# Delta-net preparation: part of a 31-tap FIR filter moved from TensorE to VectorE, with a new order of the halves

## What was changed

Of the 31 taps the seven oldest (j = 0 to 6) go to VectorE: it accumulates them for the whole sequence in a new SBUF tile `acc`, one 1024-column instruction per tap, after the masks of the attention blocks and ahead of the solve. TensorE keeps 24 taps, six per lane where it had eight (seven in the last lane). The sum after the join is no longer copied to `L` by ScalarE; VectorE adds `acc` to it and writes `L`. `lanes` gets a buffer for each half. In TensorE's order the first FIR half of sequence t-1 comes ahead of the second half's join of sequence t-2 (except in slot 8). In ScalarE's order k's Silu and Square come ahead of the copy of the lanes and of v's first tap.

```diff
--- before.py
+++ after.py
@@ -701,7 +701,8 @@
 CONV = 4
 SHORT, LONG = 3, 31
 LANES = 4
-LANE_TAPS = (LONG + LANES - 1) // LANES
+LANE_TAPS = 6
+DVE_TAPS = LONG - LANES * LANE_TAPS
 HC = CS // 2
 PAIR = CS * CS + CS
 VROW = DH + S
@@ -742,15 +743,16 @@
         prod = sb("prod", [D, 2, (HC - 1) * (HC - 1)])
         corner = sb("corner", [D, 2, NC_, CS])
         flipped, blocks = sb("flipped", [D, NC_, CS]), sb("blocks", [D, NC_, CS])
-        lanes = sb("lanes", [D, LANES, T])
+        acc = sb("acc", [D, S])
+        lanes = sb("lanes", [D, 2, LANES, T])
         p_z = [ps(f"p_z{e}", [D, S]) for e in range(2)]
         p_f = ps("p_f", [D, LANES, T])
         s_w, s_ready = sem("c_weights"), sem("c_ready")
         s_proj, s_first, s_conv, s_silu, s_beta = (sem("c_" + n) for n in ("proj", "first", "conv", "silu", "beta"))
         s_sq, s_sum, s_ln, s_rs = (sem("c_" + n) for n in ("sq", "sum", "ln", "rs"))
         s_kn, s_qn, s_kb, s_vb, s_kt = (sem("c_" + n) for n in ("kn", "qn", "kb", "vb", "kt"))
-        s_att, s_masked, s_fir, s_lanes, s_joined, s_long = (
-            sem("c_" + n) for n in ("att", "masked", "fir", "lanes", "joined", "long"))
+        s_oldest, s_att, s_masked, s_fir, s_lanes, s_joined, s_long = (
+            sem("c_" + n) for n in ("oldest", "att", "masked", "fir", "lanes", "joined", "long"))
         s_uout, s_uin, s_solve, s_sout, s_sin, s_recout, s_iout = (
             sem("c_" + n) for n in ("uout", "uin", "solve", "sout", "sin", "recout", "iout"))
         s_corner, s_blocks, s_half, s_halfcopy, s_outer, s_inverse = (
@@ -891,12 +893,11 @@
                     pe.wait_ge(s_lanes, LANES * (2 * b + 1))
                 for t in range(LANE_TAPS):
                     for lane in range(LANES):
-                        j = lane * LANE_TAPS + t
-                        if j < LONG:
-                            lo = b * VROW + DH + h * T - (LONG - 1) + j
-                            for g, r in enumerate(heads):
-                                mm = nc.tensor.matmul(p_f[heads[lane], g, :], diag[r, j, :], V[r, lo:lo + T],
-                                                      start=(t == 0), stop=(t == LANE_TAPS - 1 or j == LONG - 1))
+                        j = DVE_TAPS + lane * LANE_TAPS + t
+                        lo = b * VROW + DH + h * T - (LONG - 1) + j
+                        for g, r in enumerate(heads):
+                            mm = nc.tensor.matmul(p_f[heads[lane], g, :], diag[r, j, :], V[r, lo:lo + T],
+                                                  start=(t == 0), stop=(t == LANE_TAPS - 1))
                 mm.then_inc(s_fir, 1)
 
             def join(b, h):
@@ -910,7 +911,7 @@
                 else:
                     pe.wait_ge(s_long, 2 * b)
                 for g, r in enumerate(heads):
-                    mm = nc.tensor.matmul(p_z[0][r, 0:T], stack[:, :], lanes[:, g, :], start=True, stop=True)
+                    mm = nc.tensor.matmul(p_z[0][r, 0:T], stack[:, :], lanes[:, h, g, :], start=True, stop=True)
                 mm.then_inc(s_joined, 1)
 
             def first_product(b):
@@ -941,14 +942,15 @@
                 if real(t):
                     project(t, 0)
                     project(t, 1)
-                if real(t - 2):
-                    join(t - 2, 1)
                 if t == 1:
                     pe.wait_ge(s_ready, 3)
+                if t == B:
+                    join(t - 2, 1)
+                    attention(t - 1)
                 if real(t - 1):
-                    if t == B:
-                        attention(t - 1)
                     fir(t - 1, 0)
+                if real(t - 2) and t != B:
+                    join(t - 2, 1)
                 if real(t):
                     project(t, 2)
                     project_beta(t)
@@ -1015,14 +1017,10 @@
 
             def lanes_kept(b, h):
                 act.wait_ge(s_fir, 2 * b + h + 1)
-                if b or h:
-                    act.wait_ge(s_joined, 2 * b + h)
+                if b:
+                    act.wait_ge(s_joined, 2 * (b - 1) + h + 1)
                 for g in range(LANES):
-                    nc.scalar.copy(lanes[:, g, :], p_f[:, g, :]).then_inc(s_lanes, 1)
-
-            def long_out(b, h):
-                act.wait_ge(s_joined, 2 * b + h + 1)
-                nc.scalar.copy(L[:, b * S + h * T:b * S + (h + 1) * T], p_z[0][:, 0:T]).then_inc(s_long, 1)
+                    nc.scalar.copy(lanes[:, h, g, :], p_f[:, g, :]).then_inc(s_lanes, 1)
 
             def halves_kept(b):
                 act.wait_ge(s_half, b + 1)
@@ -1033,17 +1031,15 @@
                 if real(t):
                     first_tap(t, 0)
                     first_tap(t, 1)
-                if real(t - 2):
-                    long_out(t - 2, 1)
                 if real(t):
                     silu(t, 0)
                     squared(t, 0)
+                    silu(t, 1)
+                    squared(t, 1)
                 if real(t - 1):
                     lanes_kept(t - 1, 0)
                 if real(t):
                     first_tap(t, 2)
-                    silu(t, 1)
-                    squared(t, 1)
                     silu(t, 2)
                     gate(t)
                 if real(t):
@@ -1053,7 +1049,6 @@
                 if real(t - 1):
                     corners(t - 1)
                 if real(t - 1):
-                    long_out(t - 1, 0)
                     lanes_kept(t - 1, 1)
 
         @block.gpsimd
@@ -1112,6 +1107,26 @@
                     nc.vector.tensor_tensor(rec[:, c, ATT:ATT + CS], pa[:, :, CS:2 * CS],
                                             keep_le[:, :].unsqueeze(1).broadcast_to([D, 8, CS]), ALU.mult).then_inc(s_masked, 1)
 
+            def oldest_taps(b):
+
+                dve.wait_ge(s_silu, 3 * (b + 1))
+                if b:
+                    dve.wait_ge(s_long, 2 * b)
+                for j in range(DVE_TAPS):
+                    v = v_cols(V, b, j - (LONG - 1), S)
+                    if j:
+                        dve.wait_ge(s_oldest, DVE_TAPS * b + j)
+                        nc.vector.scalar_tensor_tensor(out=acc[:, :], in0=v, scalar=ltaps[:, j:j + 1], in1=acc[:, :],
+                                                       op0=ALU.mult, op1=ALU.add).then_inc(s_oldest, 1)
+                    else:
+                        nc.vector.tensor_scalar(acc[:, :], v, ltaps[:, j:j + 1], None, ALU.mult).then_inc(s_oldest, 1)
+
+            def long_out(b, h):
+                dve.wait_ge(s_joined, 2 * b + h + 1)
+                dve.wait_ge(s_oldest, DVE_TAPS * (b + 1))
+                nc.vector.tensor_tensor(L[:, b * S + h * T:b * S + (h + 1) * T], acc[:, h * T:(h + 1) * T], p_z[0][:, 0:T],
+                                        ALU.add).then_inc(s_long, 1)
+
             def solve(b):
 
                 dve.wait_ge(s_uin, 16 * (b + 1))
@@ -1147,6 +1162,8 @@
                     for j in range(1, CONV):
                         tap(t, 0, j)
                         tap(t, 1, j)
+                if real(t - 2):
+                    long_out(t - 2, 1)
                 if real(t - 3):
                     unflipped(t - 3)
                 if real(t):
@@ -1154,8 +1171,11 @@
                         tap(t, 2, j)
                 if real(t - 1):
                     masks(t - 1)
+                    oldest_taps(t - 1)
                 if real(t - 2):
                     solve(t - 2)
+                if real(t - 1):
+                    long_out(t - 1, 0)
                 if real(t - 3):
                     corrected(t - 3)
```

## The program it belongs to

```python
q = jax.nn.silu(dwconv(hs @ q_proj_w.T, q_conv_w)).reshape(b, l, H, DK)
k = jax.nn.silu(dwconv(hs @ k_proj_w.T, k_conv_w)).reshape(b, l, H, DK)
v = jax.nn.silu(dwconv(hs @ v_proj_w.T, v_conv_w)).reshape(b, l, H, DV)
beta = jax.nn.sigmoid(hs @ b_proj_w.T)
...
short = fir(v, fir_short_w)      # 3 taps
long_ = fir(v, fir_long_w)       # 31 taps, causal, one filter per channel
...
q, k = (l2n(q), l2n(k))
v = v * beta[..., None]
kb = k * beta[..., None]
A = jnp.where(strict_lo, kb @ jnp.swapaxes(k, -1, -2), 0.0)
Tinv = jax.scipy.linalg.solve_triangular(eye + A, ...)   # per chunk of 32
```

## Baseline

| what | value |
|---|---|
| median of 3 runs | 2667.24 us (2662.89 to 2668.46) |
| the profiled execution | 2668.28 us, span 2666.5 us |
| TensorE busy (matmul) | 2027.1 us, 76% |
| VectorE busy | 1219.2 us, 46% |
| ScalarE busy | 872.8 us, 33% |
| stretch 1440 to 1500 us: TensorE, VectorE, ScalarE busy | 43.84, 31.61, 25.57 us of 60 |

### One profiled run, no edit

How to read it: one execution, slowest core, us unless ns; L and a number is a source line. 1 busy time by engine, 2 the same in 40 slices (tenths; PEclk the granted TensorE clock), 3 DMA queues, 4 the chain that set the end, 5 groups by cost and what they waited for, 6 DMA issues and landing times. The chain is left out here.

```text
span 2666.5 us, 54368 instructions
## 1 busy us (share of the span) xinstructions
PE 2027.1 (76%) x21656; PEld 1105.3 (41%) x21656; DVE 1219.2 (46%) x2086; ACT 872.8 (33%) x1331; POOL 630.6 (24%) x396
## 2 busy tenths in 40 slices
PE   4888877699999999976766777467599873888910
PEld 1333322244444444423333444356466442568810
DVE  4888989601111100134644445247555436434434
ACT  3555555322222222245433433101132350212213
POOL 4888888600000000000000000001032200720055
PEclk7999999899999999988988888669898875999965
DMA  5555555400000000001433334346421020159922
GB/s 199 190 176 183 184 185 195 149 0 0 0 0 0 0 0 0 0 5 31 108 81 81 82 81 110 77 138 214 122 24 16 9 96 17 51 177 283 282 81 79
DMA packets 263077, 247.13 MB, mean 93 GB/s; under 512 B 146639, under 2 KB 215312, under 8 KB 262800
## 3 DMA queue, kind: packets, MB, share of 16 engines
q1 hardware_dynamic: 242818, 225.93, 28.6%
q0 software_dynamic: 5632, 12.59, 1.4%
q10 hardware_dynamic: 14478, 6.50, 0.8%
HBM read 181.01 MB, written 55.57 MB: 89 GB/s over the span
## 5 line engine op out<-in xcount | busy, mean ns | idle before, releaser
L408 POOL TENSOR_TENSOR read<-state,crow 128x1024 f32<-128x1024 f32 x128 | 301.0, 2355 | 70.4 <-DVE state L446 70.2
L210 PE MATMUL p_y<-read,centre 128*128 128x512 f32 x512 | 250.7, 607 | 0.8 <-POOL read L408 0.8
L691 DVE SCALAR_TENSOR_TENSOR X<-p_out,scales,X 128x512 f32 (+1 forms) x16 | 12.0, 750 | 492.6 <-PE p_out L637 492.6
L629 PE MATMUL p_hid<-act,h 128*128 128x512 f32 x512 | 221.6, 593 | 7.5 <-DVE act L685 7.5
L321 ACT ACTIVATE decay<-dt,negA 128x512 f32<-128x512 f32 x256 | 175.3, 687 | 143.6 <-DVE state L446 143.3
L629 PE MATMUL p_hid<-gate,h 128*128 128x512 f32 x512 | 221.0, 592 | 0.0
L446 DVE TENSOR_TENSOR_SCAN state<-decay,state,inject 128x512 f32<-128x512 f32 x128 | 163.2, 1275 | 5.8
L1061 POOL MEMSET V<- 128x256 f32 x1 | 0.3, 312 | 684.9 <-POOLq L475 684.9
L898 PE MATMUL p_f<-V,diag 32*32 32x512 f32 x3968 | 154.3, 658 | 6.0 <-issue 5.0
L446 DVE TENSOR_TENSOR_SCAN state<-decay,inject 128x512 f32<-128x512 f32 x128 | 154.5, 1207 | 0.5 <-ACT decay L321 0.4
L199 PE MATMUL p_row<-parts,select 128*128 128x512 bf16 x176 | 75.2, 427 | 103.6 <-DVE inject L431 103.5
(11 more groups left out here) (264 smaller groups left out, 3626.7 us busy)
## 6 DMA issues: line engine op xcount, KB each, us to landing
crow<-row_scratch SPq DMA_DIRECT2D x128, 512.0 KB, 3.7
wts<-in_experts SPq DMA_DIRECT2D x96, 384.0 KB, 4.2
scan_in<-record_scratch SPq DMA_DIRECT2D x32, 768.0 KB, 4.4
brow<-row_scratch SPq DMA_DIRECT2D x40, 512.0 KB, 4.9
record_scratch<-rec SPq DMA_DIRECT2D x8, 2560.0 KB, 12.3
slot_scratch<-zeros SPq DMA_DIRECT2D x12, 512.0 KB, 4.9
xin<-slot_scratch SPq DMA_DIRECT2D x96, 64.0 KB, 4.0
result_scratch<-ys ACTq DMA_DIRECT2D x96, 64.0 KB, 3.9
```

The costliest lines, as they stand in the source:

```text
L210: mm = nc.tensor.matmul(p_y[:, h, :], centre[:, :], read[:, k % READS, half[h]], start=False, stop=(n == NSTATE - 1))
L408: nc.gpsimd.tensor_tensor(read[:, k % READS, :], state[:, k % STATES, :], crow[:, k % CROWS, :], ALU.mult).then_inc(s_read, 1)
L629: mm = nc.tensor.matmul(p_hid[:, i % 4, :], wt[:, k, m * 128:(m + 1) * 128], src[:, h, k, :], start=(k == 0), stop=(k == KT - 1))
```

## Timing with the edit

The kernel now needs 1.7% less time.

The changed kernel takes 2621.59 us (median of 4 runs, 2617.47 to 2625.26) against 2667.85 us before on the same chips. The ratio is 0.9829, with a 95% interval of 0.9805 to 0.9853. That is 46.3 us faster.

What follows compares the result with a forecast made beforehand. TensorE's order sets the pace in a full slot. Up to 8.4 us in each of slots 2 to 7, about 2 in slot 1 and 5 in slot 8 make 57 us, taken as 50: 2617 us, between 2602 and 2638.

Steps and rivals of the forecast that it cites:

- The FIR half fills the wait: TensorE, full slot: first FIR half fills the 7.37 us q-tap wait; v's projection 9.6 us earlier, first product 6 us.
- At 24 of 31 taps: TensorE, first FIR half: with 24 taps and six rounds for eight, about 7.2 us, filling the idle time nearly exactly.
- The second half 2.4 us shorter in each full slot: TensorE's path: the second FIR half, 9.6 us before, becomes about 2.4 us shorter.
- Six slots with the full gain: Slots 2 to 7 gain up to 8.4 us each, slot 1 about 2 us, slot 8 5 us.
- So I count nothing: VectorE's 10.5 us of new work per slot costs nothing: the solve, some 3 us later, still precedes the second product.
- ScalarE gives some of it back: ScalarE before v's first tap: k's Silu and Square, about 2 us, and lane copies leave V taps 6 us earlier.
- Part of an earlier start lost to stalls on issue: TensorE's products stall on issue, so part of an earlier start can be lost; 50 us taken instead of 57.

## Afterwards

### Why the prediction was right, and which of its terms were wrong

The main cause of the 46 us is TensorE's new order, which puts the first FIR half into the time in which TensorE waited for the q taps: over all slots that wait fell from 45.8 to 5.3 us. Two kernels that differ in this order alone (24 taps on TensorE, ScalarE's old order) took 2653.2 us with the old one and 2608.2 with the new, 45.0 us less. With all 31 taps still on TensorE, ScalarE's old order and of the rest only the second buffer of the lanes and VectorE's write of L, the new order took 2613.8 us, ratio 0.9795 (0.9779 to 0.9811), where the whole change has 0.9829 (0.9805 to 0.9853). The time, 2621.6 us, came within 5 us of the 2617 that was forecast, but partly by luck. The sum was 57 us, and 7 were taken off because TensorE's products stall on issue (idle time in which it waits for nothing that the trace shows). The five full slots (3 to 7) needed none of that: they gave 44.3 us where 42 were put down, stalls and all. But slots 1 and 2 fell 10.5 us short for reasons that were not foreseen, and the 7 us covered most of it.

- **The FIR half fills the wait: right, and larger than forecast.** The wait for the q taps ahead of the join fell from 7.4 to 0.7 us in the slot that was read. v's projection was to come 9.6 us earlier and came 10.3 earlier; the first product was to come 6 us earlier and came 7.6 earlier. Over the five full slots the way from VectorE's scaling to the first product fell from 36.5 to 29.6 us.
- **"At 24 of 31 taps" it fills the idle time: the taps were not needed for that.** With the new orders and all 31 taps on TensorE, the 248 matmuls took 8.63 us, ended before the q taps were read, and the kernel took 2624.3 us. Moving the taps on top of the orders is worth 2.7 us, less than the intervals (0.9829 against 0.9832) can tell from nothing; the way from VectorE's scaling to the first product was no longer with 31 taps (28.9 us) than with 24 (29.6). With the old orders the taps, with VectorE's write of L, gave 16.0 us: there the first half is on the path, under the new order it is hidden.
- **The second half 2.4 us shorter in each full slot: nearly.** From the first product to the next slot's scaling the mean of the five slots fell from 28.0 to 26.1 us, 1.9 us. With the new orders and 31 taps it was 27.8, so this part is the taps'.
- **Six slots with the full gain: wrong.** Only five had it, 8.9 us each. Slot 2 gained 2.5 us where up to 8.4 were put down, and slot 1 lost 2.6 where 2 were to be gained. Slot 8 and what follows it gave 3.8 of the 5 forecast. With TensorE's order and neither taps nor ScalarE's order, slot 2 did gain 8.2 us and slot 1 lost nothing (38.5 us against 38.4), so the order was not at fault there. Slot 2's shortfall is VectorE's (next point); slot 1 took 40.7 us once ScalarE's order was added and 40.5 with the taps added in its place.
- **"So I count nothing" for VectorE: this step failed.** It looked at a full slot alone, where it holds (six of the seven passes left out changed a full slot by 0.7 us). In slot 2 TensorE has no products of an older sequence yet and is done early; there the passes delay the solve and the write of L behind it, and the next projection waited 5.8 us for that write. With six passes left out the kernel took 2611.7 us, 9.9 us less, and slot 2 was 5.0 us shorter.
- **ScalarE gives some back: right, and somewhat less than put down.** The forecast gave back 3.6 us per slot (9.6 less 6), about 2 of them for k's Silu and Square and the rest for the lane copies, which in fact stood ahead of v's first tap in the old order too. Measured it was 2.7 us (10.3 less 7.6). With ScalarE's order alone put back the V taps followed v's projection after 3.9 us instead of 6.0, and the kernel took 2608.2 us, 13.4 us less than the whole change. So this part of the change is a loss that the rest covers.
- **Part of an earlier start lost to stalls on issue: there is a loss, but it goes with the taps.** The first product's stalls came to 39.2 us before and 46.6 after, over all eight sequences. With the new orders and 31 taps they were 39.1 us, with the taps moved and the old orders 46.2. So the earlier start cost none that shows, and the 7 us more came with the moved taps. Why fewer taps make TensorE stall longer stays open.

Step by step from before: TensorE's order, with VectorE's write of L and the second buffer, -55.9 us (2669.6 to 2613.8), ScalarE's order +10.5 (to 2624.3), the taps -2.7 (to 2621.6). The steps are differences of medians and depend on their order: with 24 taps ScalarE's order costs 13.4 us, and with ScalarE's old order the taps give 5.6, which the intervals do not tell from nothing either. What the write of L on VectorE in place of ScalarE is worth by itself was not measured; the 45.0 us above hold it fixed.

### What to carry to other kernels

When an engine waits in program order for another, look first for work behind the wait that is ready already: moving it ahead was worth 45.0 us here, taking a quarter of it away in the old order 16.0, and making work shorter that is hidden in a wait gained nothing that shows. Before work goes to an engine that is idle on average, check the slots in which the pipeline fills: there the old bottleneck is short and the new work shows. A reorder on one engine that seems to come along for free, as k's Silu ahead of v's first tap did, deserves a run of its own.

### What the runs showed of the hardware

The wait cost more than its own length, since TensorE came out of it at a lower clock. The windows view (us, busy of PE, PEld, DVE, ACT, POOL, then granted clock, DMA share, GB/s) of the first FIR half, before:

```profile
1467.57:1477.14 9.57, 9.57 (x253) 5.55 (x249) 0.33 (x1) 3.98 (x4) 0.00 (x0) 0.88 0.01 3
```

and with the new orders and the same 248 matmuls:

```profile
1492.03:1500.66 8.63, 8.63 (x249) 4.96 (x248) 8.63 (x8) 2.94 (x3) 0.00 (x0) 1.00 0.57 81
```

Before, the half began 1.9 us after the end of a 7.37 us idle stretch and had 0.88 of the full clock on average, a mix of the two levels (0.50, the 1.2 GHz level, from 1467.57 to 1469.00 us and 1.00 from 1470.50 on); in the new order it follows the projections without a gap and has 1.00, the 2.4 GHz level, throughout. The same work took 1.0 us less. The Trainium skill, "TensorE: Matmul & The Clock Gate", section "What's actually happening", says that the lower clock is the default and that activity releases it. The two rows agree.

VectorE's first pass over the oldest taps, which multiplies by a scalar only, took 740 ns; the six that also add a second tensor took 1285 ns for the same 1024 columns. The Trainium skill, "VectorE: DVE Perf Modes", section "The perf-mode tier table (the rule you actually need)", gives `tensor_scalar`, with one source tensor, the 2x mode for fp32 in SBUF and `tensor_tensor`, with two, the 1x mode. The ratio here, where the instruction with two sources multiplies as well as adds, is 1.74.

What stays unexplained is the stall on issue of TensorE's products. After the change TensorE stopped for 5.56 us in the middle of a first product, with nothing that it waited for in the trace:

```profile
1468.31 1.17 PE L927 MATMUL p_z<-flipped,corner 32*32 32x32 f32 x68 [5.56 <-issue]
```

In the slot read before the change this stall was 3.90 us. The group over all eight sequences, before and after:

```profile
L926 PE MATMUL p_z<-flipped,corner 32*32 32x32 f32 x2048 | 27.6, 217 | 49.9 <-issue 39.2 <-DMA flipped<-solved_scratch 8.3 <-ACT rq L1011 2.4
...
L927 PE MATMUL p_z<-flipped,corner 32*32 32x32 f32 x2048 | 28.5, 218 | 57.0 <-issue 46.6 <-DMA flipped<-solved_scratch 8.5 <-ACT rq L1013 1.9
```

In one trace of each kernel, the three with 31 taps on TensorE, of either order, lost 39.1 to 40.8 us to issue here, and the four with 24 taps 46.2 to 46.6, also the one without six of VectorE's passes. So the stalls go with the number of FIR matmuls and not with the order or with VectorE's work. No run shows what TensorE does in them.
